# Gated linear attention on one core: the chunk state as three fp32r matmuls, its weighted values built in PSUM, and queries and gates written over the old unit

### Which function is being tuned?

```python
xc = chunked(v * dt[..., None])
G = jnp.cumsum(gc, axis=-1)
scores = jnp.einsum('bhnid,bhnjd->bhnij', qc, kc)
decay = jnp.where(causal, jnp.exp(G[..., :, None] - G[..., None, :]), 0.0)
y_intra = jnp.einsum('bhnij,bhnjd->bhnid', scores * decay, xc)
k_dec = kc * jnp.exp(Glast - G)[..., None]
cstates = jnp.einsum('bhnjd,bhnje->bhnde', k_dec, xc)      # the chunk state
# state = state * chunk_decay + cstates, chunk after chunk
y_inter = jnp.einsum('bhnid,bhnde->bhnie', qc * jnp.exp(G)[..., None], prev)
y = (y_intra + y_inter)                       # then RMS norm, times gate * sigmoid(gate), times Wo.T
```

### What was edited?

Keys and weighted values are now split into high and low fp32r parts. VectorE writes the weighted values into the bank pC, which is free between the reading of the last state and the next chunk state; ScalarE copies their high part out of the bank, VectorE subtracts it to get the low part, and three fp32r matmuls then write the chunk state into the same bank. The keys' low part is subtracted in the same way, once per unit. Two loads of output weights move behind other work in the second step of a group run, on ScalarE and on VectorE. The tiles for queries and gates shrink to one unit; a new unit is written over the chunks of the old one that are used up, in a layout that alternates. Some tiles of the prologue move to other places, and the first unit's low keys are made there (not shown).

```diff
...
-        q32 = sb("q32", 2 * R * UNIT)
-        s32 = sb("s32", 2 * R * UNIT)
+        q32 = sb("q32", R * UNIT)
+        s32 = sb("s32", R * UNIT)
...
-        vs = sb("vs", 512)
+        vsh = sb("vsh", 512, F32R)
+        vsl = sb("vsl", 512, F32R)
...
-        kn = [sb(f"kn{i}", UNIT) for i in range(2)]
+        knh = [sb(f"knh{i}", UNIT, F32R) for i in range(2)]
+        knl = [sb(f"knl{i}", UNIT, F32R) for i in range(2)]
...
-        q_v = q32[:, :].rearrange("p (u h t) -> p u h t", u=2, h=R)
-        s_v = s32[:, :].rearrange("p (u h t) -> p u h t", u=2, h=R)
+        q_v = q32[:, :].rearrange("p (a b t) -> p a b t", a=R, b=CU)
+        s_v = s32[:, :].rearrange("p (a b t) -> p a b t", a=R, b=CU)
...
         def chunk_of(v, s):
 
-            return v[:, s // CU, :, (s % CU) * C:(s % CU + 1) * C]
+            return v[:, :, s, :] if s < CU else v[:, s - CU, :, :]
+
+        def head_of(v, par, h):
+
+            return v[:, h, :, :] if par == 0 else v[:, :, h, :]
+
+        def chunks(t):
+            return t.rearrange("p (c t) -> p c t", c=CU)
...
-                pe.wait_ge(a_kn, after(u))
+                pe.wait_ge(a_kn, after(u)); pe.wait_ge(v_knl, after(u))
                 project(pK, VALUES, usb, pe_vp)
...
             def chunk_state(k, s, u):
                 if s % CU == 0:
-                    pe.wait_ge(a_kn, after(u))
-                pe.wait_ge(v_vs, after(k)); pe.wait_ge(v_st, after(k - 1))
-                mm(pC[:, :], chunk(kn, s), vs[:, :], True, True).then_inc(pe_cs, 1)
+                    pe.wait_ge(a_kn, after(u)); pe.wait_ge(v_knl, after(u))
+                pe.wait_ge(a_vsh, after(k)); pe.wait_ge(v_vsl, after(k)); pe.wait_ge(v_st, after(k - 1))
+                mm3(pC[:, :], chunk(knh, s), chunk(knl, s), vsh[:, :], vsl[:, :], True, True).then_inc(pe_cs, 1)
...
-                f(kn[usb][:, :], pK[:, :], ACT.Copy).then_inc(a_kn, 1)
+                f(knh[usb][:, :], pK[:, :], ACT.Copy).then_inc(a_kn, 1)
+
+            def weighted_hi(k):
+                act.wait_ge(v_vs, after(k))
+                f(vsh[:, :], pC[:, :], ACT.Copy).then_inc(a_vsh, 1)
...
-                    if s == 1:
-                        act.wait_ge(pe_o, after(T - 1))
-                        for k, m in o_late:
-                            w_hi(G, N, m, k)
                     if nxt:
                         exp_cum(t + 1, s + 1, T)
                     if ahead and h == 3:
                         values_t(un)
                     if not (first and s == 0):
                         y_hi(t - 1)
+                    if s == 1:
+                        act.wait_ge(pe_o, after(T - 1))
+                        for k, m in o_late:
+                            w_hi(G, N, m, k)
                     if ahead and h == 2:
                         keys(un, usb, K - 1 if s < CU else K + CU - 1)
+                    if s < KEPT:
+                        weighted_hi(K + s)
...
             def weighted_values(k, s, u):
-                dve.wait_ge(pe_cs, after(k - 1))
+                dve.wait_ge(pe_cs, after(k - 1)); dve.wait_ge(v_st, after(k - 1))
                 if s % CU == 0:
                     dve.wait_ge(a_v, after(u))
-                tt(heads(vs[:, :]), chunk(v32, s).unsqueeze(1).to_broadcast([P, R, D]),
+                tt(heads(pC[:, :]), chunk(v32, s).unsqueeze(1).to_broadcast([P, R, D]),
                    ahead_v[:, W, s, :].unsqueeze(2).to_broadcast([P, R, D]), ALU.mult).then_inc(v_vs, 1)
+
+            def weighted_lo(k):
+                dve.wait_ge(a_vsh, after(k))
+                minus(vsl[:, :], pC[:, :], vsh[:, :]).then_inc(v_vsl, 1)
+
+            def keys_lo(u, usb):
+                dve.wait_ge(a_kn, after(u))
+                minus(knl[usb][:, :], pK[:, :], knh[usb][:, :]).then_inc(v_knl, 1)
...
+                    if s < KEPT:
+                        weighted_values(K + s, s, U + s // CU)
                     if s == 1:
                         for k, m in o_late:
                             w_lo(N + m, SLOT[m], k)
-                    if s < KEPT:
-                        weighted_values(K + s, s, U + s // CU)
                     if look:
                         rope(t + CU, usb)
+                    if look and h == 2:
+                        keys_lo(U + s // CU + 1, usb)
+                    if s < KEPT:
+                        weighted_lo(K + s)
...
-            def q_sum(p, par, h):
+            def q_sum(p, par, h, free=None):
                 pool.wait_ge(v_rope, after(p))
-                tt(q_v[:, par, h, :], tq[:, :], tr[:, :], ALU.add).then_inc(g_q, 1)
+                if free is not None:
+                    pool.wait_ge(g_qe, after(free))
+                tt(head_of(q_v, par, h), chunks(tq[:, :]), chunks(tr[:, :]), ALU.add).then_inc(g_q, 1)
...
-            def silu(p, par, h):
+            def silu(p, par, h, free=None):
                 pool.wait_ge(a_sg, after(p))
-                tt(s_v[:, par, h, :], gcb[:, :], sg[:, :], ALU.mult).then_inc(g_silu, 1)
+                if free is not None:
+                    pool.wait_ge(g_t, after(free))
+                tt(head_of(s_v, par, h), chunks(gcb[:, :]), chunks(sg[:, :]), ALU.mult).then_inc(g_silu, 1)
...
-                        silu(t + CU - 1, 1 if 0 < s <= CU else 0, (s - 1) % CU)
+                        silu(t + CU - 1, 1 if 0 < s <= CU else 0, (s - 1) % CU,
+                             None if first and s == 0 else t - 1)
...
-                        q_sum(t + CU, usb, s % CU)
+                        q_sum(t + CU, usb, s % CU, t)
...
```

More of the change, by code:

```diff
@@ L185, in build @@
         biasB = st32[:, :]
[L186 to L192, removed]
+        ashwin = fg[1][:, 0:KT * 2 * RANK].rearrange("p (k r) -> p k r", k=KT)
+        gateP = [fg[1][:, 256 + i * 16:272 + i * 16].rearrange("p (t b) -> p t b", t=NT) for i in range(BATCH)]
+        delta = fg[1][:, 288:320]
+        dtbB = fg[1][:, 320:352]
+        expA = fg[1][:, 352:384]
+        dtT = [q32[0:HEADS, i * 512:(i + 1) * 512] for i in range(4)]
+        soft = [s32[:, i * 512:(i + 1) * 512] for i in range(4)]
         stats = small[:, 0:12].rearrange("p (i c) -> p i c", i=2)
@@ L222, in build @@
         act_names = ("w_hi", "expg", "decay", "ysq", "ysq_hi", "vT", "v32", "kn", "ln_ss", "rms", "y_hi",
-                     "exp_gate", "ln_gate", "sigm")
-        (a_wh, a_eg, a_dec, a_y2, a_y2h, a_vT, a_v, a_kn, a_ln, a_r, a_yh, a_e, a_u, a_sg) = act_sems = [
+                     "exp_gate", "ln_gate", "sigm", "vs_hi")
+        (a_wh, a_eg, a_dec, a_y2, a_y2h, a_vT, a_v, a_kn, a_ln, a_r, a_yh, a_e, a_u, a_sg, a_vsh) = act_sems = [
             sem("act_" + n) for n in act_names]
         dve_names = ("scal", "negg", "s_decayed", "weighted", "rope", "w_lo", "acc", "krope", "state",
-                     "ysq_lo", "ygated", "gclamp")
-        (v_scal, v_neg, v_sf, v_vs, v_rope, w_lo_done, v_acc, v_kr, v_st, v_y2l, v_yg, v_gc) = dve_sems = [
+                     "ysq_lo", "ygated", "gclamp", "vs_lo", "kn_lo")
+        (v_scal, v_neg, v_sf, v_vs, v_rope, w_lo_done, v_acc, v_kr, v_st, v_y2l, v_yg, v_gc, v_vsl, v_knl) = dve_sems = [
             sem("dve_" + n) for n in dve_names]
@@ L270, in nth @@
             return first_slabs.index(k)
-        gl_res = [kT[1], kn[1]]
+        gl_res = [fg[0], fx[0]]
         GL_OUT = TILES // 2 * 16
@@ L1327, in _ @@
             rope(1, 0)
+            keys_lo(0, 0)
             gate_clamp(1)
```

### What did one profiled run look like?

One profiled execution on the slowest core, in us unless ns is written; L12 is line 12 of the kernel. 1 busy time (PEld: TensorE's weight loads), 2 busy tenths in 40 slices (PEclk: granted clock), 3 DMA queues, 4 the chain that ended last, 5 costly groups with the idle time before them and its releaser, 6 DMA issues. The chain is left out here.

```text
span 1905.2 us, 27497 instructions
## 1 busy us (share of the span) xinstructions
PE 1854.3 (97%) x8024; PEld 1406.9 (74%) x8024; DVE 1256.4 (66%) x2425; ACT 1086.4 (57%) x2124; POOL 1035.9 (54%) x858
## 2 busy tenths in 40 slices
PE   5989999999999999999999999999999999999996
PEld 4767777777777777777777777777777777777774
DVE  5576667676666666667677767666666666766663
ACT  4555566555555655565556555655565556555653
POOL 3345555555555555555566655555555555555564
PEclk9999999999999999999999999999999999999998
DMA  7322111111111111020343211111111102111112
GB/s 228 116 89 73 51 55 54 52 56 38 65 51 57 59 44 61 28 83 35 131 144 110 59 53 56 40 64 52 56 59 44 61 28 83 33 66 50 56 61 83
DMA packets 69594, 127.66 MB, mean 67 GB/s; under 512 B 7505, under 2 KB 8097, under 8 KB 69537
## 3 DMA queue, kind: packets, MB, share of 16 engines
q1 hardware_dynamic: 68880, 125.33, 20.3%
q0 software_dynamic: 656, 1.64, 0.3%
HBM read 114.10 MB, written 12.85 MB: 67 GB/s over the span
## 5 line engine op out<-in xcount | busy, mean ns | idle before, releaser
L469 PE MATMUL pO<-wh,yq 128*128 128x512 f32 (+1 forms) x1032 | 348.6, 398 | 5.9 <-POOL yq L1378 5.6
L1373 POOL TENSOR_TENSOR yw<-yw,s 128x512 f32<-128x512 f32 x128 | 165.7, 1294 | 276.5 <-ACT yw L767 276.5
L1378 POOL TENSOR_TENSOR yq<-yw,yq 128x512 fp32r<-128x512 f32 x128 | 183.4, 1433 | 199.4 <-ACT yq L767 199.4
L469 PE MATMUL pQ<-xh,wh 128*128 128x512 f32 x512 | 250.4, 489 | 0.0
L1046 DVE SCALAR_TENSOR_TENSOR dec<-pS,scal,dec 128x128 f32<-128x128 f32 x512 | 143.9, 343 | 159.5 <-PE pS L469 126.2
L767 ACT ACTIVATE yq<-yw 128x512 fp32r<-128x512 f32 x128 | 81.0, 633 | 286.4 <-DVE yw L1095 286.4
L767 ACT ACTIVATE pZ<-pY 128x512 f32<-128x512 f32 x128 | 74.5, 582 | 296.9 <-PE pY L469 296.9
L469 PEld LDWEIGHTS pO<-wh,yq 128*128 128x128 f32 (+1 forms) x1032 | 195.6, 190 | 52.4 <-issue 6.5
L469 PE MATMUL pG<-xh,wh 128*128 128x512 f32 x512 | 218.5, 427 | 0.0
L1353 POOL TENSOR_SCALAR_AFFINE_SELECT dec<-gb 128x512 f32<-128x512 f32 x128 | 84.2, 658 | 241.2 <-issue 131.0
L469 PE MATMUL pO<-wl,yq 128*128 128x512 f32 x512 | 203.4, 397 | 0.0
(11 more groups left out here) (185 smaller groups left out, 4102.8 us busy)
## 6 DMA issues: line engine op xcount, KB each, us to landing
raw<-wstream SPq DMA_DIRECT2D x224, 256.0 KB, 4.0
gb<-decay_rows SPq DMA_DIRECT2D x128, 256.0 KB, 3.5
acc<-x SPq DMA_DIRECT2D x16, 256.0 KB, 8.3
fg<-gate_layer SPq DMA_DIRECT2D x16, 256.0 KB, 2.9
fx<-x SPq DMA_DIRECT2D x16, 256.0 KB, 3.3
out<-fg SPq DMA_DIRECT2D x16, 256.0 KB, 2.1
x_hi<-xh SPq DMA_DIRECT2D x2, 1024.0 KB, 4.9
x_lo<-xl SPq DMA_DIRECT2D x2, 1024.0 KB, 7.4
```

What stands on the lines that cost most here:

```text
L469: return nc.tensor.matmul(o, l, r, start=start, stop=stop)
L1373: tt(heads(yw[:, :]), heads(yw[:, :]), chunk_of(s_v, s), ALU.mult).then_inc(g_t, 1)
L1378: tt(yl[:, :], yw[:, :], yh[:, :].bitcast(F32), ALU.subtract).then_inc(g_yl, 1)
```

### What were the times without the change?

| | before |
|---|---|
| time, median of 3 runs | 1906.57 us (1904.7 to 1907.3) |
| the profiled execution: own time / span | 1907.01 us / 1905.2 us |
| TensorE matmuls (PE) | 1854.3 us busy, 97% of the span |
| TensorE weight loads (PEld) | 1406.9 us, 74% |
| VectorE (DVE) | 1256.4 us, 66%, 2425 instructions |
| ScalarE (ACT) | 1086.4 us, 57%, 2124 instructions |
| GpSimd (POOL) | 1035.9 us, 54%, 858 instructions |
| granted TensorE clock, mean | 0.993 of full speed |

### Faster or slower?

Change in run time: +0.98%.

| | before | after |
|---|---|---|
| time, median | 1906.93 us (4 runs, 1904.7 to 1909.23) | 1926.9 us (4 runs, 1921.29 to 1927.86) |
| ratio after / before | | 1.0098, 95% interval 1.0081 to 1.0116 |
| profiled execution: own time / span | 1907.01 / 1905.2 us | 1921.29 / 1919.5 us |
| granted TensorE clock in it, mean | 0.993 | 0.994 |

The forecast was 1888 us, faster. The kernel became slower by 20 us. The profiled execution of the change is the fastest of its four; it is 14 us longer than the profiled one before.

The account below looks back on a forecast made before the run. TensorE was taken to bound the kernel from 200 to 1800 us, with the work added on other engines hidden: 1906.6 - 19 = 1888 us, 8 times in 10 between 1883 and 1896 us.

Parts of the forecast that it names:

- TensorE sets the end, and three fp32r matmuls are shorter than one f32 matmul by 0.17 us: TensorE bounds 200 to 1800 us; per chunk state 0.69 us replaces 0.86 us, 112 x 0.17 = 19 us gained.
- The layout written in place costs nothing: Queries and gates written in place wait only for earlier work in GpSimd's own order, so they add no time.
- VectorE has room, and the two new subtractions still fit: Third step of a group run: two added subtractions take 1.4 us, yet the squares' low part still arrives in time.
- a margin of 1.9 us in the third step: Squares' low part done at 958.05 us, TensorE's sum of squares wants it at 959.97 us, before the change.
- The forecast's share for VectorE: VectorE's busy share of the profiled 200 us stretch was to rise from 0.68 to about 0.74.
- It would be tightest in the last group run of a sequence, with more room in the others: Third step: barely fits in a sequence's last group run; others lack the gate layer product there, 1.1 us.
- The way named for a slower result: Low parts come late; 32 steps with both new subtractions show 1.4 us each to TensorE: 1933 us; slower, chance 0.07.

### Why was the prediction wrong?

**The main cause.** The change put two subtractions of VectorE (0.69 us each) ahead of three older ones, which make the low parts of newly loaded weights. That pushed the older ones, 1.8 us later, into the time in which GpSimd does its sum and its product for the queries. There they take 4.37 us in place of 1.90 us, the low part of the squares comes too late, and TensorE waits for it: 27.7 us in 20 waits after, 0.9 us in one wait before. With the three older subtractions put back ahead of the new ones, all work kept, the kernel took 1894.1 us in place of 1926.9 us; with GpSimd's two operations cut short and VectorE's order left alone it took 1892.6 us. The page titled "SBUF — State Buffer" of the Trainium skill, section "Who interferes with whom", says that a VectorE instruction with two SBUF inputs contends with a GpSimd instruction that reads SBUF. This case's traces agree: the weight subtractions read two SBUF tiles and grow, while the subtraction of the low weighted values reads one and PSUM. It stays between 0.680 and 0.694 us in all 112 cases after the change, 62 of which overlap with GpSimd's work, and at 0.673 to 0.693 us with the older subtractions put back ahead, where 110 of 112 overlap.

**TensorE sets the end, and three fp32r matmuls are shorter than one f32 matmul by 0.17 us: right.** The chunk state went from 0.86 us to 0.68 us, and steps where nothing waited became shorter by 0.16 to 0.19 us in nearly all group runs (12.66 us to 12.50 us in the fourth). With the collision out of the way, one f32 matmul in place of the three cost 19.7 us (1913.8 us against 1894.1 us), of which about 3 us belong to one step that lost TensorE clock; the forecast was 19 us.

**The layout written in place costs nothing: not tried alone.** GpSimd's write of the gates kept its 1.29 us in the trace, and the whole change with only one order mended is 13 to 14 us faster than before. That is 5 to 6 us short of the 19 us; one step that still collides, 19.10 us long where 15.27 us is usual, accounts for 3.8 us of it, so little can hide in the layout.

**VectorE has room, and the two new subtractions still fit: this step failed.** The forecast took 1.4 us of new work from a margin of 1.9 us in the third step and left every other duration of that step as it was. Counted from the start of the step's scores (948.57 us before, 952.84 us after), the weight subtractions began at 5.94 us before and at 7.76 us after, 1.8 us later. The two new subtractions are 1.2 us of that from start to start (959.40 to 960.60). The weighted values, which also read two SBUF tiles and took 0.93 us before and 1.24 us after, are 0.3 us, and VectorE began the step's first work 0.4 us later. That alone would still have fitted. But the weight subtractions then took 2.5 us more, and 0.4 us came back from the product behind them. The low part of the squares ended 3.9 us later (13.34 us in place of 9.48 us), twice the margin. The step that failed is thus the delay put at 1.4 us, with the slowing by GpSimd put at nothing; it measured 3.9 us. ScalarE was not in the way: it still sat idle for 0.5 us before its square. The forecast's share for VectorE, 0.74 of the stretch from 800 to 1000 us, came out at 151.31 of 200 us, 0.76, and said nothing of this.

**It would be tightest in the last group run of a sequence, with more room in the others: right in the order, wrong in that the room was enough.** The third step was 16.9 us long in 13 of the 16 group runs and 17.5 us in the last one of the first sequence; before it was 15.46 us in all. It was 18.06 us in the first one of the second sequence. The last one of that sequence has no weight subtractions and took 15.27 us. The overlap with GpSimd does not need the work that only the last group run has.

**The way named for a slower result was half right.** It said that the low parts come late, and they did; it priced 1.4 us in all 32 steps with both new subtractions, 1933 us. That this is near the measured 1926.9 us is luck. In fact the third steps, with three weight subtractions, lost a mean of 1.4 us against before, and the seventh steps, with two, lost nothing in 14 of the 15 group runs that have them; the fifth steps, also with three, lost a mean of 0.2 us.

**Range and chances.** A range of 13 us (1883 to 1896 us) and a chance of 0.07 for slower rested on a margin worked out from durations that held only while VectorE and GpSimd overlapped as before. With the order mended, 1894.1 us lies inside that range.

### What carries over to other kernels?

When work is put in ahead of an operation that reads two SBUF tiles on VectorE, look at what GpSimd does at the new time of that operation, not only whether the sum of durations fits: here new work priced at 1.4 us became 3.9 us of delay. Put additions that read PSUM into the time in which GpSimd is busy, and keep the operations with two SBUF inputs in the time in which it is idle; that order alone was worth 33 us. A margin read from a trace holds only as long as the two engines keep their places to each other.

### What did the runs show of the hardware?

- Both engines pay in a collision, and they pay in turns. A weight subtraction that takes 0.69 us alone took up to 1.78 us, GpSimd's sum 1.73 us in place of 1.30 us, and its mask up to 1.18 us in place of 0.64 us. In the change's third step each weight subtraction ended about 0.54 us behind the GpSimd operation that it started under, and each of GpSimd's sum and product 1.15 us behind the subtraction that it started under. Three subtractions in a row so lost 0.3, 1.1 and 1.1 us.
- A near tie at the start decides the sum. In the change with one f32 matmul, two third steps in which GpSimd's mask and the first weight subtraction started within 0.01 us of each other were 17.05 us and 15.91 us long: the three subtractions took 4.56 us in one, where the mask kept its 0.64 us, and 3.42 us in the other, where it grew to 1.18 us. While a collision is there, a gain can hide: that f32 matmul costs 17 to 20 us without the collision, and with it the median moved by 0.6 us and the profiled execution by 13 us. How much of the difference such ties made was not measured.
- A pause of TensorE can cost more than its length. With one f32 matmul and the weight subtractions first, the granted clock behind a pause of 2.91 us was 0.50 in a stretch of 5 us, the lower of its two levels (1.2 GHz), and that third step took 21.90 us. The same step with three fp32r matmuls had a pause of 2.92 us, kept a granted clock of 1.00 and took 19.10 us. Why the clock fell in one and not in the other stays open.
- The mean granted clock of an execution does not foretell its time. Over the changed kernel's executions the one with 0.994 took 1921.3 us and the three with 0.991 took 1926.3 to 1927.9 us; with one f32 matmul in it the execution with 0.994 was the slowest, 1934.6 us, and those with 0.992 and 0.993 took 1925.4 to 1929.0 us.
